# Down projections interleaved from block 0 on, with weight loads of 256 KB of which three, later two, are under way

### What is the reference?

```python
xn = _layernorm(x)
x  = x + attention(xn, Wq, bq, Wk, bk, Wv, bv) + ffn(xn, w1, s1, w3, s3, w2, s2)

# ffn: every 128x128 block of w1, w3, w2 has its own scale
g = xn @ dequant(w1, s1).T          # 512 -> 1792
u = xn @ dequant(w3, s3).T          # 512 -> 1792
y = (silu(g) * u) @ dequant(w2, s2).T   # 1792 -> 512

# attention, within one token: q, k, v as (d=16) x (heads); k, v repeated 4 times over heads
scores = einsum('bsdh,bseh->bsde', q, k) / 4
out    = einsum('bsde,bseh->bsdh', softmax(scores), v)
```

### What does the change do?

- Loads: gate and up are loaded apart, keys and values in two halves, queries in four quarters, so every weight load is 256 KB. Two loads of x and the first three of weights are issued at once; from there a load is issued when the one three places ahead of it has landed, and from block 8 on when the one two places ahead has. Each has a semaphore of its own.
- Order: down 0 stands behind gate and up of block 2, down 1 behind those of block 3, and from there each down two blocks late. Keys, values and queries come behind down 1. The weights of the down projections 0 and 1 are scaled, rounded and split earlier on VectorE, ScalarE and GpSimd, and block 3 is scaled and split matrix by matrix.
- The second tile's keys, values and queries use the bank `ps_g[:, 1]`, no longer the bank of the down sums; their bias matmul moves between the two tiles.
- A down projection takes its parts in the order high-high, low-high, high-low, and waits for each low part where it is first used.
- VectorE scales one gate and up pair in each step from 4 to 10.

```diff
-    BY_MATRIX = 3
+    BY_MATRIX = 4
-    SCALE_AT = {4: [7], 5: [8, 9], 6: [10], 7: [11], 9: [12], 10: [13]}
+    SCALE_AT = {n: [n + 3] for n in range(4, NBLK - 3)}
-    DN_AT = {4: [2, 3]} | {n: [n - 1] for n in range(5, NBLK - 3)} | {NBLK - 3: [NBLK - 4, NBLK - 3], NBLK - 2: [NBLK - 2, LAST]}
+    DN_AT = {n: [n - 1] for n in range(4, NBLK - 3)} | {NBLK - 3: [NBLK - 4, NBLK - 3], NBLK - 2: [NBLK - 2, LAST]}
-    DOWN_AT = {4: [0, 1], 5: [2, 3]} | {n: [n - 2] for n in range(6, NBLK)}
+    DOWN_AT = {n: [n - 2] for n in range(2, NBLK)}
...
             for t in range(TILES):
                 sp.dma_start(acc[:, t], x_tiles[t]).then_inc(x_in[t], 16)
-            sp.dma_start(w_raw[:, 0, GATE], w_all[0, :, GATE]).then_inc(gu_in[0], 16)
-            sp.dma_start(w_raw[:, 0, UP], w_all[0, :, UP]).then_inc(up0_in, 16)
-            for n in range(1, 4):
-                load_gate_up(n)
-            sp.dma_start(wkv[:], wkv_all).then_inc(wkv_in, 16)
-            sp.dma_start(wq_raw[:], wq).then_inc(wq_in, 16)
-            for n in range(4, NBLK):
-                load_gate_up(n)
-                load_down(n - 4)
-            for n in range(NBLK - 4, NBLK):
-                load_down(n)
+            load_gate(0)
+            load_up(0)
+            load_gate(1)
+            sp.wait_ge(gate_in[0], 16)
+            load_up(1)
+            sp.wait_ge(up_in[0], 16)
+            load_gate(2)
+            sp.wait_ge(gate_in[1], 16)
+            load_up(2)
+            sp.wait_ge(up_in[1], 16)
+            load_down(0)
...
+            for n in range(5, 8):
+                sp.wait_ge(gate_in[n - 1], 16)
+                load_gate(n)
+                sp.wait_ge(up_in[n - 1], 16)
+                load_up(n)
+                sp.wait_ge(dn_in[n - 3], 16)
+                load_down(n - 2)
+            for n in range(8, NBLK):
+                sp.wait_ge(up_in[n - 1], 16)
+                load_gate(n)
+                sp.wait_ge(dn_in[n - 3], 16)
+                load_up(n)
+                sp.wait_ge(gate_in[n], 16)
+                load_down(n - 2)
...
-                return [(hi, w_hi), (hi, w_lo), (lo, w_hi)]
+                return [(hi, w_hi), (lo, w_hi), (hi, w_lo)]
...
             for n in range(1, NBLK):
                 gate_up(n)
-                if n == 3:
-                    for t in range(TILES):
-                        keys_values_queries(t)
                 for earlier in DOWN_AT.get(n, []):
                     down(earlier)
+                if n == 3:
+                    keys_values_queries(0)
+
+                    pe.wait_ge(silu_done, n + 1)
+                    spread_biases(1)
+                    keys_values_queries(1)
+                if n == 4:
+                    pe.wait_ge(kv_moved, 1)
...
# VectorE, blocks 0 to 6
             hidden_product(0)
-            scale_gate_up(3)
+            scale_down(0)
+            scale_matrix(3, GATE)
             hidden_lo(0)
+            scale_matrix(3, UP)
+            scale_down(1)
             hidden_product(1)
             hidden_lo(1)
-            sum_query_weights()
-            scale_gate_up(4)
-            query_weights_lo()
             hidden_product(2)
             hidden_lo(2)
+            sum_query_weights()
+            query_weights_lo()
+            scale_gate_up(4)
             hidden_product(3)
-            scale_down(0)
-            scale_down(1)
             scale_gate_up(5)
```

More of the change, by code:

```diff
@@ L133, in fused_block @@
         x_in = [sem(f"x_in{t}") for t in range(TILES)]
-        gu_in = [sem(f"gu_in{n}") for n in range(NBLK)]
+        gate_in = [sem(f"gate_in{n}") for n in range(NBLK)]
+        up_in = [sem(f"up_in{n}") for n in range(NBLK)]
         dn_in = [sem(f"dn_in{n}") for n in range(NBLK)]
-        up0_in, scales_in, bias_in, wkv_in, wq_in, stored = (
-            sem(s) for s in ("up0_in", "scales_in", "bias_in", "wkv_in", "wq_in", "stored"))
+        kv_in = [sem(f"kv_in{i}") for i in range(2)]
+        q_in = [sem(f"q_in{kb}") for kb in range(KB)]
+        scales_in, bias_in, stored = (sem(s) for s in ("scales_in", "bias_in", "stored"))
         warm_up_set, eps_set, ones_set, row_cleared, ident_set, ln_ops, sqrt_done, centred, xn_act_done, xn_dve_done, t_done = (
@@ L168, in _, with load_gate, load_up, load_keys_values @@
         def _(sp):
-            def load_gate_up(n):
-                sp.dma_start(w_raw[:, n, GATE:UP + 1], w_all[n, :, GATE:UP + 1]).then_inc(gu_in[n], 16)
+            def load_gate(n):
+                sp.dma_start(w_raw[:, n, GATE], w_all[n, :, GATE]).then_inc(gate_in[n], 16)
+            def load_up(n):
+                sp.dma_start(w_raw[:, n, UP], w_all[n, :, UP]).then_inc(up_in[n], 16)
             def load_down(n):
                 sp.dma_start(w_raw[:, n, DOWN], w_all[n, :, DOWN]).then_inc(dn_in[n], 16)
+            def load_keys_values(half):
+                sp.dma_start(wkv[:, KB_HALVES[half]], wkv_all[:, KB_HALVES[half]]).then_inc(kv_in[half], 16)
@@ L175, in _, with load_queries @@
+            def load_queries(kb):
+                sp.dma_start(wq_raw[:, kb], wq[:, kb]).then_inc(q_in[kb], 16)
             for t in range(TILES):
                 sp.dma_start(acc[:, t], x_tiles[t]).then_inc(x_in[t], 16)
-            sp.dma_start(w_raw[:, 0, GATE], w_all[0, :, GATE]).then_inc(gu_in[0], 16)
-            sp.dma_start(w_raw[:, 0, UP], w_all[0, :, UP]).then_inc(up0_in, 16)
-            for n in range(1, 4):
-                load_gate_up(n)
-            sp.dma_start(wkv[:], wkv_all).then_inc(wkv_in, 16)
@@ new lines, in _ @@
+            sp.wait_ge(up_in[1], 16)
+            load_down(0)
+            sp.wait_ge(gate_in[2], 16)
+            load_gate(3)
+            sp.wait_ge(up_in[2], 16)
+            load_up(3)
+            sp.wait_ge(dn_in[0], 16)
+            load_down(1)
+            sp.wait_ge(gate_in[3], 16)
+            load_keys_values(0)
+            sp.wait_ge(up_in[3], 16)
+            load_keys_values(1)
+            sp.wait_ge(dn_in[1], 16)
+            load_queries(0)
+            sp.wait_ge(kv_in[0], 16)
@@ new lines, in _ @@
+            load_queries(1)
+            sp.wait_ge(kv_in[1], 16)
+            load_queries(2)
+            sp.wait_ge(q_in[0], 16)
+            load_queries(3)
+            sp.wait_ge(q_in[1], 16)
+            load_gate(4)
+            sp.wait_ge(q_in[2], 16)
+            load_up(4)
+            sp.wait_ge(q_in[3], 16)
+            load_down(2)
+            for n in range(5, 8):
[5 more added lines that the diff above has]
+                load_down(n - 2)
@@ L188, in _ @@
+            for n in range(8, NBLK):
[5 more added lines that the diff above has]
+                load_down(n - 2)
+            sp.wait_ge(up_in[LAST], 16)
+            load_down(LAST - 1)
+            sp.wait_ge(dn_in[LAST - 2], 16)
+            load_down(LAST)
             for i, (t, cols, _) in enumerate(OUT_PIECES):
@@ L216, in keys_values_queries_of, with spread_biases @@
             def keys_values_queries_of(t):
-                return ps_y[:, t, 0:QKV] if t else ps_kv[:].rearrange("p t n -> p (t n)")[:, 0:QKV]
-            def spread_biases():
-                pe.wait_ge(bias_lo_done, 1)
-                for t in range(TILES):
-                    pe.matmul(keys_values_queries_of(t), ones_r[:], bias_parts[:], start=True, stop=False)
+                return ps_g[:, 1, 0:QKV] if t else ps_kv[:].rearrange("p t n -> p (t n)")[:, 0:QKV]
+            def spread_biases(t):
+                pe.matmul(keys_values_queries_of(t), ones_r[:], bias_parts[:], start=True, stop=False)
             def keys_values_queries(t):
@@ L279, in down_parts @@
                 w_hi, w_lo = dn_hi[:, n % DN_RING], dn_lo[:, n % DN_RING]
-                return [(hi, w_hi), (hi, w_lo), (lo, w_hi)]
+                return [(hi, w_hi), (lo, w_hi), (hi, w_lo)]
             def down_tile(n, t, to, cols=slice(0, E), first=False, final=False):
                 for i, (h, w) in enumerate(down_parts(n)):
+                    if i == 1:
+                        pe.wait_ge(hlo_done, n + 1)
+                    if i == 2:
+                        pe.wait_ge(dn_lo_done, n + 1)
                     last = pe.matmul(to, h[:, t * P:(t + 1) * P], w[:, cols], start=first and i == 0,
@@ L288, in wait_down @@
             def wait_down(n):
-                pe.wait_ge(dn_lo_done, n + 1)
-                pe.wait_ge(hlo_done, n + 1)
+                pe.wait_ge(dn_hi_done, n + 1)
+                pe.wait_ge(hhi_done, n + 1)
             def down(n):
-                if n == 0:
-                    pe.wait_ge(kv_moved, 1)
                 wait_down(n)
@@ L318, in _ @@
                 transpose_half(half)
-            spread_biases()
+            pe.wait_ge(bias_lo_done, 1)
+            spread_biases(0)
             first_gate_up()
@@ L346, in key_value_weights_hi @@
             def key_value_weights_hi():
-                act.wait_ge(wkv_in, 16)
+                act.wait_ge(kv_in[0], 16)
+                act.wait_ge(kv_in[1], 16)
```

(36 more changed lines are left out.)

### What does the profiler show before the change?

How to read it: one execution, slowest core, us unless ns; L and a number is a source line. 1 busy time by engine, 2 the same in 40 slices (tenths; PEclk the granted TensorE clock), 3 DMA queues, 4 the chain that set the end, 5 groups by cost and what they waited for, 6 DMA issues and landing times.

```text
span 86.7 us, 1378 instructions; the slowest of 8 cores (84.7 to 86.7 us)
## 1 busy us (share of the span) xinstructions
PE 79.6 (92%) x474; PEld 71.5 (83%) x474; DVE 64.3 (74%) x81; ACT 56.2 (65%) x124; POOL 58.7 (68%) x44
## 2 busy tenths in 40 slices
PE   2499989999999999999999999999999999999910
PEld 1053779999999998998999999898989999998900
DVE  0087499669979899559959797793999883986510
ACT  1554389963618998194193957999995999941000
POOL 6250546999997689949709689079599879992000
PEclk9999999998888888888888888888888888888885
DMA  0979999999999999999920000000000000000060
GB/s 11 284 189 294 261 331 342 308 357 352 322 317 352 318 356 323 351 328 356 250 88 4 0 0 0 0 0 8 0 0 0 0 0 0 0 0 0 0 246 4
DMA packets 5240, 13.77 MB, mean 159 GB/s; under 512 B 589, under 2 KB 882, under 8 KB 5106
## 3 DMA queue, kind: packets, MB, share of 16 engines
q1 hardware_dynamic: 5184, 13.63, 48.7%
q10 hardware_dynamic: 50, 0.06, 0.2%
HBM read 13.16 MB, written 0.52 MB: 158 GB/s over the span
## 4 chain that ended last, share of the span: by engine, by line
PE 88%; DMA 3%; DVE 2%; ACTq 1%; ACT 1%; issue 0%
PE ps_u L273 24%; PE ps_g L273 24%; PE ps_y L284 24%; PE ps_g L197 4%; DMA scale_row<-scales 3%; PE ps_kv L237 3%; PE ps_y L237 3%; PE ps_u L258 2%; PE ps_g L258 1%; PE ps_scale L213 1%; PE ps_y L207 1%; PE ps_scale L284 1%; PE ps_kv L284 1%; DVE xT_hi L543 1%; ACTq L410 1%; ACT gu_hi L364 1%
## 5 line engine op out<-in xcount | busy, mean ns | idle before, releaser
L461 POOL TENSOR_TENSOR gu_lo<-w_raw,gu_hi 128x1024 fp32r<-128x1024 f32 x11 | 27.2, 2474 | 0.9 <-ACT gu_hi L370 0.9
L466 POOL TENSOR_TENSOR dn_lo<-w_raw,dn_hi 128x512 fp32r<-128x512 f32 x14 | 19.0, 1364 | 10.6 <-ACT dn_hi L387 10.5
L377 ACT ACTIVATE w_raw<-w_raw,scale 128x128 f32<-128x128 f32 x48 | 15.4, 398 | 0.0
L568 DVE TENSOR_TENSOR w_raw<-w_raw,ps_scale 128x1024 f32<-128x1024 f32 x11 | 13.2, 1213 | 0.0
L491 POOL TENSOR_TENSOR gu_lo<-w_raw,gu_hi 128x512 fp32r<-128x512 f32 x6 | 7.6, 1291 | 5.8 <-ACT gu_hi L364 5.8
L402 ACT ACTIVATE gate<-ps_g 128x256 f32<-128x256 f32 x14 | 5.4, 383 | 9.6 <-PE ps_g L273 9.4
L370 ACT CAST gu_hi<-w_raw 128x1024 fp32r<-128x1024 f32 x11 | 11.5, 1044 | 0.0
L284 PE MATMUL ps_y<-dn_lo,h_hi 128*128 128x512 f32 x26 | 11.3, 434 | 0.0
L284 PE MATMUL ps_y<-dn_hi,h_hi 128*128 128x512 f32 x26 | 11.3, 434 | 0.0
L284 PE MATMUL ps_y<-dn_hi,h_lo 128*128 128x512 f32 x26 | 11.2, 433 | 0.0
L586 DVE TENSOR_TENSOR h_lo<-ps_u,h_hi 128x256 fp32r<-128x256 f32 x14 | 5.9, 422 | 6.1 <-ACT h_hi L408 6.1
(11 more groups left out here) (118 smaller groups left out, 146.5 us busy)
## 6 DMA issues: line engine op xcount, KB each, us to landing
w_raw<-w_all SPq DMA_DIRECT2D x13, 512.0 KB, 16.0
w_raw<-w_all SPq DMA_DIRECT2D x16, 256.0 KB, 15.1
wq_raw<-wq SPq DMA_DIRECT2D x1, 1024.0 KB, 13.2
acc<-x SPq DMA_DIRECT2D x2, 256.0 KB, 3.4
wkv<-wkv_all SPq DMA_DIRECT2D x1, 512.0 KB, 10.7
out<-acc SPq DMA_DIRECT2D x1, 256.0 KB, 2.2
out<-acc SPq DMA_DIRECT2D x2, 128.0 KB, 2.5
bias_raw<-biases ACTq DMA_DIRECT2D x1, 54.0 KB
```

The lines of the kernel that those rows point to most:

```text
L377: last = nc.scalar.mul(w, w, scale[:, n, s:s + 1])
L461: nc.gpsimd.tensor_tensor(gu_lo[:, n % GU_RING], w_raw[:, n, GATE:UP + 1], gu_hi[:, n % GU_RING].bitcast(F32), ALU.subtract).then_inc(gu_l ...
L466: nc.gpsimd.tensor_tensor(dn_lo[:, n % DN_RING], w_raw[:, n, DOWN], dn_hi[:, n % DN_RING].bitcast(F32), ALU.subtract).then_inc(dn_lo_done, 1)
L568: nc.vector.tensor_tensor(w, w, scale_operand(scale_ps[:, n], 0, 2 * KB), ALU.mult).then_inc(gu_scaled, 1)
```

### How long did it take before?

| | before |
|---|---|
| time, median of 3 runs | 88.11 us (88.02 to 88.26) |
| profiled execution, its own time | 88.84 us |
| its span, slowest core (core 2) | 86.7 us |
| spans of the 8 cores | 84.7 to 86.7 us |
| mean granted TensorE clock of the cores | 0.842 to 0.854 |
| TensorE busy | 79.6 us (92%) |
| VectorE, GpSimd, ScalarE busy | 64.3, 58.7, 56.2 us |
| DMA | 13.77 MB, 159 GB/s over the span |

### What was predicted before the run?

The prediction took TensorE to bound the kernel; its matmuls only move, so the terms on TensorE summed to 0 and the forecast was 88.1 us, range 87.5 to 88.9.

### Did it help?

| | before | after |
|---|---|---|
| time, median of 4 runs | 88.19 us (88.02 to 88.40) | 94.0 us (92.3 to 95.72) |
| profiled execution, its own time | 88.84 us | 92.3 us |
| its span, slowest core | 86.7 us (core 2) | 90.3 us (core 5) |
| spans of the 8 cores | 84.7 to 86.7 us | 85.4 to 90.3 us |
| mean granted TensorE clock of the cores | 0.842 to 0.854 | 0.874 to 0.980 |

What follows compares the result with a forecast made beforehand.

Steps and rivals of the forecast that it cites:

- That TensorE bounds the kernel and that its work stays the same: Whole kernel: TensorE runs without a gap from block 0; no matmul removed or added, sum on TensorE 0.
- the landing of the query weights: Before keys, values and queries: last query load expected at 20 us, low part ready some 2 us before TensorE needs it.
- The way to slower that was named: Three loads under way move some 220 GB/s, queries land near 24 us, time 89.1 us; chance of slower 0.27.
- The price of a wait: In the slower case, TensorE waits about 1 us for the queries, and the time is 89.1 us.
- That the clock would fall near 19 us as before: TensorE clock: order up to block 2 stays, so the clock should fall where it did, near 19 us.
- That later loads run well ahead: Loads behind the last query load: they run well ahead; no size given.
- That GpSimd and the order of the down projections do no harm: Interleaved blocks: about 3.7 us of GpSimd splitting against 4.8 us of TensorE; down 0 and 1 (3.2 us) only move.

### Why was the prediction wrong?

The forecast was no change, 88.1 us. The changed kernel took 94.0 us in the median, 1.053 times the kernel before.

- **That TensorE bounds the kernel and that its work stays the same** was right: 474 matmuls in both profiles, 79.6 us busy before and 79.8 after, and on the slowest core no gap outside of one place.
- **The step that failed is the landing of the query weights.** The forecast put it at 20 us with three loads under way and found 2 us to spare. It landed at 27.6 us on the slowest core, and the sum over it started at 25.6 to 29.0 us over the cores. TensorE was through with its other work at 26.1 us and waited 4.75 us. I had taken the rate of a full queue (342 GB/s) with a small discount; with three loads of 256 KB under way the cores moved 191 to 210 GB/s from 6 to 24 us, with the DMA engines busy 0.75 to 0.83 of the time, where a full queue of loads of 256 KB to 1 MB had moved 321 to 326 GB/s. Nothing in the profile before measured a short queue; but its loads took a median of 15 to 16 us to land because they stood behind others, and the one number near an unloaded load, 3.4 us for the 256 KB loads of x, gives 3 x 0.262 MB / 3.4 us = 231 GB/s. That was the division to make. It is still too high, since a weight load took 3.9 us with three under way, which gives the 200 GB/s.
- **The queries in quarters had no term in the landing.** With all loads issued at once, the rate fell to 112 to 265 GB/s for the three us in which the quarters moved, and their sum started at 21.9 to 24.0 us, where one piece of 1 MB had let it start at 17.9 to 18.8 us before. An estimate gives 1.6 us of that to the loads of down 0 and 1, which now stand ahead of the queries (0.52 MB at 321 GB/s); the fall of the rate is the likely rest. What the quarters cost with three loads under way was not measured alone.
- **The way to slower that was named** (220 GB/s, queries at 24 us, a wait of 1 us, 89.1 us) was what happened, but milder in each number than what came: about 200 GB/s, 27.6 us, 4.75 us, 94.0 us. The forecast gave all of slower a chance of 0.27.
- **The price of a wait was missing a term.** The forecast took a wait of 1 us as 1 us. Around the end of the wait the granted clock was 0.50, the level of 1.2 GHz, for 3.4 us, and the first 12 matmuls behind it took 3.71 us instead of 2.36: 1.35 us more. A bias matmul that the change moved there added 0.37 us, and had been put at nothing too. With all loads issued at once but the queries moved 15 loads back, cores that had a clock of 1.00 before the gap waited 11.9 us more than with the queries in their place, and their spans grew by 13.9 us.
- **That the clock would fall near 19 us as before** was wrong: all eight cores stood at 1.00 from 6 to 24 us, where before they had 0.93 to 0.95. It gave back 0.78 us ahead of the wait and 0.47 us behind it. That it came with fewer loads under way does not show that they are the reason: on another chip the clock stood at 1.00 there with all loads at once as well, and the kernel before had a mean clock of 0.99 to 1.00 on most cores. What decides it is open.
- **That later loads run well ahead** was wrong, though it did not stop TensorE on the slowest core: VectorE waited 2.7 us for gate and up weights there, and 2.7 to 5.2 us over the cores, where before it waited 0.2 us at most.
- **That GpSimd and the order of the down projections do no harm** held as far as the main loss goes. With the loads issued at once and the new order kept the kernel took 84.65 us against 84.73 before (84.12 to 84.73 in its four shortest executions), and with the old order and the new loads 96.76 us. The splits of one block took GpSimd 2.47 + 1.36 = 3.8 us before, not 3.7, which changes nothing. With the limit only behind the queries 1.5 us remained on another chip; there VectorE waited 2.4 to 6.2 us for weight loads, so the limit is the likely reason, but it was not tried alone.

**The main cause** of the slower kernel is the limit on the loads under way during the first 18 loads: it delays the query weights from before TensorE needs them to after. Taking the waits away for those 18 loads alone brought the changed kernel from 91.76 to 85.23 us, on a chip where the kernel before takes 83.76 us.

The page "HBM Reference" of the Trainium skill (section "Specifications (TRN2)") puts a core's share at about 358 GB/s when both cores of a pair stream. The 321 to 326 GB/s of before, means from 6 to 24 us, agree with that share. The 200 GB/s of after lie much further below it, and came back to 267 to 301 GB/s when the waits between the loads were taken away, so the memory's share was not what held them.

### What carries over to other kernels?

A limit on the loads under way is a limit on the rate: the bytes under way, divided by the time that one load takes to land. Work that rate out from the trace, and remember that the time to land grows with the number under way (3.8 to 4.4 us with three here, 4.5 to 5.5 with four). Then compare the landing of each tensor with the time at which the busiest engine needs it; one late tensor is enough, whatever the average over the kernel says. Limit a stream of loads only behind the last load that has little slack, and add the slow clock behind a wait to the price of the wait.

### What did the runs show of the hardware that was not expected?

- One load more under way brought little: 193 GB/s with three (new loads in the old order), 219 with four, 282 with all at once (means over the cores, 6 to 24 us, all on one chip). The median landing of a weight load in the first 24 us rose from 3.8 to 4.4 us over the cores to 4.5 to 5.5.
- Loads of one size were not alike. Weight pieces of 256 KB at full rate moved 308 to 317 GB/s from 6 to 24 us with the queries issued later, close to the 321 to 326 of larger loads; the four query pieces of 256 KB brought the same stream down to 59 to 186 GB/s from 28 to 31 us, and to 112 to 265 GB/s from 15 to 18 us where they stood earlier. Where they moved, the fall moved with them.
- A load landed well after its share of the bytes had moved: all at once, core 0 had moved 23.9 us x 245 GB/s = 5.9 MB when the queries were in, which end at 4.7 MB of the sequence. With the fall of the rate above, this is why the mean rate gave too early a landing in both runs with all loads at once.
- On core 5 after, the fall of the clock to 0.50 came at the end of the idle time: the windows show 1.00 up to 30 us and 0.80 from 30 to 31, and TensorE resumed at 30.83. So nearly the whole low stretch lay on work. With the queries moved back and idle times of 10.7 to 13.7 us, the clock was at 0.50 on every core by 32 us, up to 10 us before TensorE resumed at 36.8 to 38.6, and stayed there for some us of work.
- Behind the gap, cores of one die had different clocks. The windows of core 1 and, below, core 2 of the kernel after (same die), 70 to 80 us:

```profile
70.00:80.00 10.00, 10.00 (x66) 9.47 (x65) 8.02 (x8) 9.67 (x27) 8.95 (x6) 0.81 0.23 72
```

```profile
70.00:80.00 10.00, 9.30 (x66) 8.58 (x66) 8.41 (x8) 9.17 (x25) 8.97 (x6) 1.00 0.34 82
```

Core 1 took 88.2 us and core 2 86.8, though core 2 had waited longer for the queries (4.9 against 3.8 us), and 1.2 us more for GpSimd at its higher clock. The page "TensorE: Matmul & The Clock Gate" of the Trainium skill (section "Seeing it yourself") tells of a limiter that takes the whole die to 13/16 of the clock once three of its cores run dense matmuls. The 0.81 of before agrees with it; that cores 0 and 1 stood at 0.81 and cores 2 and 3 at 1.00 from 42 to 80 us does not fit a limit for the whole die, and the measurement decides. Cores 4 and 5 (0.81) and 6 and 7 (1.00) of the other die show the same: here the clock went by pairs of cores.
- The same kernel before took 88.19, 84.73 and 83.76 us on the three chips of these runs, so times are compared on one chip only.
